# Late expert tables in two parts, pad rows on two queues, and a transposition moved, in an attention and mixture-of-experts kernel

**Trace summary.** The page is one execution under the profiler, slowest core; times in us unless marked ns, Lnnn a source line. Parts: engine busy times, 40 slices in busy tenths (PEclk is TensorE's granted clock), DMA queues, the critical chain, the costliest instruction groups (busy, mean ns, idle before and its releaser), DMA issues.

```text
span 401.9 us, 8401 instructions
## 1 busy us (share of the span) xinstructions
PE 355.9 (89%) x2290; PEld 217.4 (54%) x2291; DVE 255.5 (64%) x706; ACT 170.5 (42%) x330; POOL 140.7 (35%) x196
## 2 busy tenths in 40 slices
PE   2586999799999998999899779998899999999991
PEld 1463555355575565665566324764456665665661
DVE  5777687587998869996789731657424443434441
ACT  2212475466656666555655744152122222122220
POOL 2312233225434555251533442126503233323333
PEclk9977899699999999998999986999999999999997
DMA  5376347645466854667255636014211111011100
GB/s 162 100 251 174 106 130 228 220 137 153 142 208 211 265 158 151 190 195 224 83 157 159 232 112 221 15 41 164 75 42 34 30 51 49 33 42 40 36 2 0
DMA packets 37983, 50.47 MB, mean 126 GB/s; under 512 B 5440, under 2 KB 29123, under 8 KB 37955
## 3 DMA queue, kind: packets, MB, share of 16 engines
q1 hardware_dynamic: 34512, 44.68, 36.3%
q0 software_dynamic: 1872, 4.22, 3.0%
q10 hardware_dynamic: 1571, 1.23, 1.0%
HBM read 31.88 MB, written 17.33 MB: 122 GB/s over the span
## 4 chain that ended last, share of the span: by engine, by line
PE 74%; DVE 8%; issue 4%; SPq 4%; ACT 4%; DMA 3%; POOL 2%; POOLq 0%; ACTq 0%; DVEq 0%
PE pa L580 19%; PE pv L735 10%; PE pa L561 9%; PE pb L580 8%; PE pb L702 8%; PE pa L671 7%; PE pa L673 3%; PE pb L591 2%; ACT probs L897 2%; SPq L430 2%; PE pa L742 2%; SPq L453 2%; DVE row_max L1102 1%; PE pv L574 1%; DMA down<-maxT 1%
## 5 line engine op out<-in xcount | busy, mean ns | idle before, releaser
L897 ACT ACTIVATE probs<-pb 128x512 f32<-128x512 f32 x160 | 89.6, 596 | 44.1 <-PE pb L702 43.0
L671 PE MATMUL pa<-down 96*128 96x256 bf16 (+3 forms) x256 | 66.3, 315 | 5.4 <-DMA down<-part 4.4
L702 PE MATMUL pb<-down 99*128 99x512 bf16 (+3 forms) x256 | 59.9, 310 | 7.0 <-ACT probs L897 3.2
L1238 POOL TENSOR_SCALAR_AFFINE_SELECT probs<-probs 128x512 f32<-128x512 f32 x64 | 39.7, 638 | 74.4 <-ACT probs L897 74.4
L673 PE MATMUL pa<-causal,ident_b 128*128 128x128 bf16 x256 | 50.4, 228 | 0.0
L1252 POOL DMA_INDIRECT out_dram<-probs,zi x23 | 25.1, 1090 | 69.1 <-DVE probs L991 67.5
L580 PE MATMUL pa<-gate,probs 128*128 x92 | 45.4, 617 | 2.3 <-ACT probs L844 1.7
L735 PE MATMUL pv<-probs,vv 128*32 128x256 f32 (+3 forms) x512 | 45.1, 474 | 2.6 <-POOL probs L1238 2.6
L966 DVE TENSOR_TENSOR probs<-pa,probs 128x512 f32<-128x512 f32 x23 | 15.9, 690 | 47.2 <-PE pa L580 42.1
L580 PE MATMUL pb<-down,probs 128*128 x184 | 43.8, 381 | 1.5 <-ACT probs L850 1.5
L580 PE MATMUL pa<-up,probs 128*128 x92 | 43.5, 595 | 0.1
(11 more groups left out here) (151 smaller groups left out, 507.4 us busy)
## 6 DMA issues: line engine op xcount, KB each, us to landing
qk_stacks<-part SPq DMA_DIRECT2D x84, 128.0 KB, 2.1
down<-qk_stacks SPq DMA_DIRECT2D x28, 384.0 KB, 4.4
gate<-L_ffn_gate_w_dram SPq DMA_DIRECT2D x8, 512.0 KB, 5.9
up<-L_ffn_up_w_dram SPq DMA_DIRECT2D x8, 512.0 KB, 6.8
down<-L_ffn_down_w_dram SPq DMA_DIRECT2D x8, 512.0 KB, 4.9
xs<-expert_rows SPq DMA_DIRECT2D x23, 129.0 KB, 2.1
xr<-L_attn_x_dram SPq DMA_DIRECT2D x4, 512.0 KB, 3.8
x_in<-x_turned_dram SPq DMA_DIRECT2D x3, 512.0 KB, 6.9
```

The source lines that it names most:

```text
L671: nc.tensor.matmul(dst[:, 0:w], q_stack[0:KS, hh_, qt * P:w], k_stack[0:KS, hh_, 0:w], start=True, stop=False)
L702: return nc.tensor.matmul(pb[:, u % 2, col:col + w], k_stack[0:KM, hh_, kt * P:(kt + 1) * P], q_stack[0:KM, hh_, kt * P:T], start=True, st ...
L897: nc.scalar.activation(probs[:, u, :], pb[:, u % 2, :], ACT.Exp, scale=SCORE_SCALE)\
L1238: return g_.affine_select(out=view, in_=view, pattern=[[0, k] for k in blocks] + [[1, P]], compare_op=ALU.is_ge, fill=0.0, base=0, channel ...
```

**Old kernel.**

| what | value |
|---|---|
| median of 3 runs | 403.19 us (402.84 to 405.08) |
| profiled execution, its time and its span | 403.65 us, span 401.9 us |
| busy share of TensorE, VectorE, ScalarE, GpSimd | 89%, 64%, 42%, 35% |
| share of TensorE in the chain that ended last | 74% |
| granted TensorE clock from 258 to 398 us | 1.00 |
| eight padding stores issued by SyncE | from 271.04, 8.66 us |
| first load of late rows issued | 282.28 us |
| first late rows transposed, copied by ScalarE | 285.93 (0.38 us), 286.35 (0.38 us) |

**Computes.**

```python
x = L0_attn_x                                   # 4 x 512 x 256
x = _layernorm(x + _L0_attn_ref(x, Wq, Wc, Wk, Wv, Wo, bo))
# _L0_ffn_ref:
route = jax.nn.sigmoid(x @ router_w)            # 8 experts
max_ind = jnp.argmax(route, axis=1)
max_prob = jnp.take_along_axis(route, max_ind[:, None], axis=1)
for e in range(num_experts):
    mask = (max_ind == e)[:, None]
    h = jax.nn.silu(x @ gate_w[e]) * (x @ up_w[e])
    out = out + jnp.where(mask, h @ down_w[e], 0.0)
out = out * max_prob
x = _layernorm(x + out)
```

**Change tried.** The tables of the late tiles are made in two calls: TL0 counts the tiles of each expert, TL1, after F1 of tile 3, fills the tables. Of the eight padding stores five stay with SyncE and three are issued by ScalarE in a new item PE0. TensorE waits for the late tables and transposes the rows of the first late tile between the transposition of the last early inner product and its down product; before, both stood behind that down product.

```diff
--- before.py
+++ after.py
@@ -124,7 +124,9 @@
 
 
 EPILOGUE = items("PV1 PV2 F00 OT LR DW XB F10 YT0 YT1 F01 WO0 WO1 ST F11 RV LN F21 F02 "
-                 "XN0 XN1 F12 R0 R1 F22 RK SC0 SC1 F03 SC2 TL SC3 F13 F23 F04 F14 F24 FE", NG)
+                 "XN0 XN1 F12 R0 R1 F22 RK SC0 SC1 F03 SC2 TL0 SC3 F13 PE0 TL1 F23 F04 F14 F24 FE", NG)
+SP_PADS = 5
+
 SLOTS = 4
 UNITS = ("Q", "C", "K", "V", "S", "M", "OT", "YT", "WO", "XN", "R", "RK")
 
@@ -430,6 +432,11 @@
                         engine.dma_start(stack[term:KS:TERMS, g * GH:(g + 1) * GH, :],
                                      parts[i][p][rows:rows + GH * HS, g * CC // NG, :]).then_inc(stack_in[g], 16)
 
+        def write_pad(engine, e):
+
+            row = engine.value_load(pad_tab[0:1, e:e + 1], min_val=e * REGION, max_val=(e + 1) * REGION - P)
+            engine.dma_start(rows_dram[bass.ds(row, P), :], padding[:]).then_inc(pads_out, 16)
+
         block = ctx.enter_context(nc.Block())
 
 
@@ -535,9 +542,8 @@
 
             sp.dma_start(rows_dram[PAD_ROW:PAD_ROW + P, :], padding[:]).then_inc(pads_out, 16)
             sp.wait_ge(ends_ready, 1)
-            for e in range(NE):
-                row = sp.value_load(pad_tab[0:1, e:e + 1], min_val=e * REGION, max_val=(e + 1) * REGION - P)
-                sp.dma_start(rows_dram[bass.ds(row, P), :], padding[:]).then_inc(pads_out, 16)
+            for e in range(SP_PADS):
+                write_pad(sp, e)
             sp.wait_ge(tables_ready, 2)
             sp.wait_ge(pads_out, (NE + 1) * 16)
             sp.wait_ge(scattered, NB * 64)
@@ -795,6 +801,8 @@
                         third_step(*tile(0, 0, u))
                     elif name == "FE":
                         turn_inner(*tile(0, 0, EARLY - 1))
+                        pe.wait_ge(tables_ready, 2)
+                        turn_rows(*tile(0, 0, EARLY))
                         down_of(*tile(0, 0, EARLY - 1))
                     if name in UNITS:
                         last.then_inc(unit_ready, 1)
@@ -804,8 +812,6 @@
             run(NB - 1, EPILOGUE, U_END, 0)
 
 
-            pe.wait_ge(tables_ready, 2)
-            turn_rows(*tile(0, 0, EARLY))
             first_step(*tile(0, 0, EARLY), follows=False)
             second_step(*tile(0, 0, EARLY))
             first_step(*tile(0, 0, EARLY + 1))
@@ -926,6 +932,10 @@
                         first_step(*tile(0, 0, u), follows=u > 0)
                     elif name == "F1" and u < EARLY - 1:
                         rows_turned(*tile(0, 0, u + 1))
+                    elif name == "PE":
+                        act.wait_ge(ends_ready, 1)
+                        for e in range(SP_PADS, NE):
+                            write_pad(act, e)
                     elif name == "FE":
                         inner_turned(*tile(0, 0, EARLY - 1))
 
@@ -1002,11 +1012,18 @@
                 if norm_too:
                     norm(*tile(pair, odd, -2))
 
-            def make_tables(early):
+            def make_tables(early, part):
 
                 t0, t1 = (0, EARLY) if early else (EARLY, NT)
-                n = t1 - t0
                 rows, tiles, upto, before, start = (t8[:, k, :] for k in range(5))
+
+                if part == 0:
+                    count_tiles(early, rows, tiles, upto, before, start)
+                if part == 0 and not early:
+                    return
+                fill_tables(early, t0, t1, upto, before, start)
+
+            def count_tiles(early, rows, tiles, upto, before, start):
 
                 chain.link(V.tensor_tensor(rows, next_row[:], region0[:], ALU.subtract))
                 if not early:
@@ -1022,6 +1039,10 @@
 
                 chain.link(V.tensor_tensor_scan(upto, one8[:], tiles, 0.0, ALU.mult, ALU.add))
                 chain.link(V.tensor_tensor(before, upto, tiles, ALU.subtract))
+
+            def fill_tables(early, t0, t1, upto, before, start):
+
+                n = t1 - t0
 
                 def by_tile(a):
                     return a.rearrange("p (o e) -> p o e", o=1).to_broadcast([P, n, NE])
@@ -1172,7 +1193,7 @@
                         if order is EPILOGUE:
                             V.tensor_copy(pad_tab[:], next_row[:]).then_inc(ends_ready, 1)
                     elif name in ("TE", "TL"):
-                        make_tables(early=name == "TE")
+                        make_tables(name == "TE", u)
                     elif name == "F0":
                         first_step(*tile(0, 0, u), outer_too=u > 1)
                     elif name == "F1":
```

**Forecast.** TensorE was taken to set the end around the change; +1.1 for the later down product, +0.2 for tile 4's inner product and -1.0 for the turned rows gave +0.3 us, so 403.5 us, range 401.6 to 405.2.

**After the run.** The kernel now needs 0.70% more time.

The changed kernel takes 405.50 us, the median of 20 runs, against 403.27 us of the kernel before (20 runs); the ratio is 1.0070 with a 95% interval of 1.0045 to 1.0094. It is slower by 0.7%, and 405.50 lies just above the forecast range.

What follows compares the result with a forecast made beforehand.

Steps and rivals of the forecast that it cites:

- +0.3 us in one stretch: Up to the first late gate product: +1.1 later down product, +0.2 inner product of tile 4, -1.0 turned rows.
- the wait for the silu product goes away: On TensorE, tile 3: with the tables split, the transposition can start at about 277.2 where it started at 278.43.
- VectorE sits idle for GpSimd's power: Norm of tile 1, ahead of the fill, waits for power ending at 276.76; fill from 277.2, outer sum 281.5 to 282.0.
- the down product of tile 3 starts at 282.1: On TensorE, against 281.00 before: it overwrites what tile 2's outer sum reads, so a new wait of 2.4 us.
- From there: down product 1.75: TensorE after 282.1: down product 1.75, transposition and copy 1.5, last early down product 1.75, back to back to 287.1 to 287.3.
- +0.2 for the inner product of tile 4: Added 0.2 us because VectorE now makes the inner product of tile 4 late.
- turning the late rows ahead takes 1.0 us away: Transposition turned ahead removes nearly all of the 1.0 us between last early down product and first late gate product.
- this is carried through the late tiles unchanged: The +0.3 us at the first late gate product passes unchanged through the late tiles to the end.
- The way to a slower end: First late rows, loaded only after 281.5, land behind 285.5 and hold the last down product: 405.5 us; slower given 0.12.

**Why the prediction was wrong.**

The forecast was 403.5 us, no change within 0.5%, from +0.3 us in one stretch: from VectorE's cast of the last destinations (dest_i), just ahead of what the change moves, to the first gate product of the late tiles. Measured were 405.50 against 403.27 us, a ratio of 1.0070 (1.0045 to 1.0094), and in the profiled executions that stretch took 18.53 us against 16.85, +1.68.

The main cause of the loss is the split of the tables: alone it gives a ratio of 1.0072 (1.0024 to 1.0119), and with it alone undone the kernel has 0.9957 (0.9912 to 1.0002). It acts in two steps. On VectorE the norm of tile 1 now stands between the silu product of tile 3 and the filling of the tables, and waits for GpSimd; VectorE is idle for 2.41 us, the filling and the outer sum of tile 2 end later, and TensorE's down product of tile 3, which overwrites what that sum reads, starts 1.06 us later. And TensorE, idle for 2.85 us ahead of this product, comes back at a granted clock of 0.50, the 1.2 GHz level: the product takes 3.45 us where it took 1.89.

Point by point:

- That the wait for the silu product goes away: right. The transposition of tile 3 follows the gate product at once, where it waited 1.22 us.
- That VectorE sits idle for GpSimd's power, and the down product of tile 3 starts at 282.1: right. It started 12.04 us behind the cast of the last destinations; added to that cast's time before, 270.02, this is 282.06. TensorE's wait was forecast at 2.4 us and was 2.85, since the up product ahead of it ended at 278.06, or 279.21 in the same terms, and not at 279.7.
- "From there: down product 1.75": this step failed. The sum took the duration of a product that had run without a long gap ahead of it. The same product behind the new gap took 3.29 us up to the next transposition, where it took 1.73: 1.56 more. The forecast named the wait and did not ask what clock TensorE would have after it.
- "+0.2 for the inner product of tile 4": it doesn't show behind the slow down product. The inner product was ready at 282.60, while TensorE came to its transposition only at 284.20, and from there to the last early down product it is 1.37 us before and after.
- That turning the late rows ahead takes 1.0 us away: right, 0.94 measured; with the split undone too, the late gate product starts 1.83 us behind the start of the last early down product, where it was 2.77.
- That this is carried through the late tiles unchanged: right, 115.03 us before and 114.90 after from the first late gate product to the end.
- The way to a slower end that was named was late rows. It was priced at 405.5 us, and that this is the measured time is a coincidence: in the changed kernel the rows were loaded at 281.03 and turned at 284.64 without a wait. It showed only where another change had made the rest quicker: with the norm of tile 1 moved behind the filling, TensorE was idle for 1.36 us ahead of their transposition.

With three extra products in the gap, whose result isn't used, TensorE's granted clock stayed at 1.00, VectorE's wait stayed (2.42 us), the down product of tile 3 started at the same place (12.06 us behind dest_i against 12.04) and took 1.99 us, and the stretch was 17.15 us, 0.30 over the kernel before: the +0.3 of the forecast, with +0.16 in place of its +0.2 for the two steps behind the start of that product. The ratio was then 0.9989 (0.9954 to 1.0025). So the error in the stretch is the one term, the length of a product behind the gap. The Trainium skill, page "TensorE: Matmul & The Clock Gate", section "Why this matters for your kernels", advises against long idle gaps between bursts of matmuls, since the clock falls behind them. These runs agree, by 3.45 us against 1.89 behind a gap of 2.85 us.

What stays open is the size of the loss. The stretch of the profiled execution is longer by 1.68 us, the interval of the ratio says 1.8 to 3.8 us, and the means of all 20 executions on each side (405.24 and 403.57 us) differ by 1.67. The half clock doesn't last equally long: with the split alone it held two down products, 3.78 and 3.77 us, and the stretch was 22.22 us, 5.37 over the kernel before. The clock averaged over a whole execution, on record for each, points the same way: 0.948 in the mean of the changed kernel's 20, 0.954 in 58 of the kernel before that ran beside the experiments, 0.951 with the split alone and 0.955 with the three extra products. The first two are of different sets of runs, so this is a hint that many executions lose more to the clock than the profiled one, and no more.

**What to carry to other kernels.**

When work is moved ahead of a long block on one engine, look at everything that goes with it: here VectorE's silu product was wanted early, but the norm bound to it waited for GpSimd, and the tables and the outer sum behind it came later. A new gap on TensorE costs more than its length if the clock falls in it (3.45 us in place of 1.89 here), so ask of each new wait what the next products will run at; three extra products in it, whose result isn't used, brought back 1.4 us. And when the first wait is taken away, the next ones (here pads that land 3 us after their issue, and a buffer that a store still reads) take over a part.

**What the runs showed of the hardware.**

- In the changed kernel a gap of 2.85 us between float32 products, in a part at a granted clock of 1.00, was followed by about 3.4 us at 0.50; with the split of the tables alone a gap of 2.72 us was followed by 0.50 from 280 to 289 us without a break. With the gap filled by extra products there was no fall.
- The length of the gaps alone doesn't tell. With the norm of tile 1 behind the filling, gaps of 0.31, 1.36 and 0.46 us within 5 us ended in a fall (in an execution longer than this kernel's median by 3.5 us); with the late rows turned later besides, gaps of 0.32, 1.48 and 0.56 us within 7 us did not, nor did 1.22, 0.77 and 0.56 us within 8.5 us in the kernel before. And all eight traces have one gap of 2.60 us that ends between 72.9 and 75.4 us, in the attention part that no edit touches: behind it the clock was at 0.50 for 3.4 to 6.7 us in seven of them, and in the changed kernel it stayed at 1.00. In the same windows, the kernel before and then the changed one:

```profile
76.00:80.00 4.00, 4.00 (x34) 0.50 0.86 258
```

```profile
76.00:80.00 4.00, 4.00 (x37) 1.00 0.98 284
```

- Each padding store takes about 1.07 us of the issuing queue's time (8.66 us for eight, 5.33 for five on SyncE, 3.18 for three on ScalarE). On two queues the issuing ends 7.95 us behind the start of dest_i, on one 9.68. A store of ScalarE's queue lands a median of 2.8 us after its issue in the changed kernel and 3.0 with the norm behind the filling, one of SyncE's 2.2 and 2.6.
- A 128x512 float32 product is recorded as two instructions and takes 0.9 us at a granted clock of 1.00 (2.74 us for three).
